# Weights and distances joined to the stages around them in a two-layer decoder

### What is the reference?

```python
x = _layernorm(x + _L0_attn_ref(x, ...))                      # self-attention, 16 heads
x = _layernorm(x + _L0_xattn_ref(x, ctx_1024, ...))           # cross attention to 77 rows
x = _layernorm(x + _L0_ffn_ref(x, ...))
x = _layernorm(x + _L1_attn_ref(x, decay, Wq, Wv, Wg, Wo, ...))  # retention
x = _layernorm(x + _L1_xattn_ref(ctx_1024, x))                # alignment
x = _layernorm(x + _L1_ffn_ref(x, ...))

# inside _L0_xattn_ref
q = (xn @ w_q).reshape(B, SQ, 16, 64)
kv = context @ w_kv
out = (softmax(q * SCALE @ k.T) @ v).reshape(B, SQ, INNER) @ w_out + b_out
return out * jnp.tanh(gate[0])

# inside _L1_attn_ref
state = _decay_scan(v, decay)
y = layernorm(q * state) * silu(x @ Wg.T)
return y @ Wo.T

# inside _L1_xattn_ref, for each batch
D = sqrt(maximum(aa + bb - 2.0 * (a @ b.T), 0.0))             # 77 x 1024 distances
R = _dtw_cost(D)                                              # then backtrack and sum
```

### What does the change do?

The keys of the self-attention (`Ks`) lie in the memory of `XT`, where the raw cross weights were loaded before. The self-attention's last groups issue the loads of those weights into keys that are done with; the output weights are loaded in the cross-weight stage. The products for VW run over batches 0 and 1 and then over 2 and 3; the reload of VW for a pair of batches is issued when that pair is stored, and the cross attention waits for it batch by batch. The second part of the first feed-forward issues the loads of the retention's weights. The distance stage is gone: the retention does block n-1's products in step n, ScalarE squares and clamps, roots are taken in groups of two blocks (the last two singly) and refined in three VectorE passes instead of four, and the store and load of a batch follow. The alignment stage itself is not changed.

```diff
-        Ks = sb("Ks", [P, NG, GH, S], BF16)
+        Ks = env.XT[:].rearrange("p c n -> p (c n)").bitcast(BF16).rearrange("p (g h n) -> p g h n", g=NG, h=GH)
...
+                raw = env.cross_raw
+                sp.dma_start(raw.context, A["ctx_1024"].rearrange("b k c -> k b c")).then_inc(raw.loaded, 16)
+                sp.dma_start(raw.gate[:], A["L0_xattn_gate"].partition_broadcast(P)).then_inc(raw.loaded, 16)
+                sp.dma_start(raw.bo, A["L0_xattn_b_out"].rearrange("(o n) -> o n", o=1)).then_inc(raw.loaded, 16)
+                with nc.allow_non_contiguous_dma(reason="a column per partition"):
+                    for k, name in enumerate(("L0_xattn_ln_gamma", "L0_xattn_ln_beta")):
+                        sp.dma_start(env.x_gb[:, k, :], A[name].rearrange("(c p) -> p c", p=P)).then_inc(raw.loaded, 16)
+                sp.wait_ge(t_done, GH * NS * (GROUPS - 2))
+                sp.dma_start(raw.wkv, A["L0_xattn_w_kv"].rearrange("(c p) n -> p c n", p=P)).then_inc(raw.loaded, 16)
+                sp.wait_ge(t_done, GH * NS * (GROUPS - 1))
+                sp.dma_start(raw.wq, A["L0_xattn_w_q"].rearrange("(c p) n -> p c n", p=P)).then_inc(raw.loaded, 16)
                 sp.wait_ge(nm_loaded, 48 * GROUPS)
...
+class CrossRaw:
...
+        flat = env.XT[:].rearrange("p c n -> p (c n)")
...
+        self.wkv = flat[:, 0:4 * INNER].rearrange("p (c n) -> p c n", c=CH)
+        self.wq = flat[:, 4 * INNER:6 * INNER].rearrange("p (c n) -> p c n", c=CH)
+        self.wo = flat[:, 6 * INNER:8 * INNER].rearrange("p (m n) -> p m n", n=D)
+        small = env.ctx3[:].rearrange("k b t c -> k (b t c)").bitcast(F32)
+        self.context = small[:, 0:B * D].rearrange("k (b c) -> k b c", b=B)
+        self.bo = small[0:1, B * D:B * D + D]
+        self.gate = ctx.enter_context(nc.sbuf_tensor("gate", [P, 1], F32))
+        sem = ctx.enter_context(semaphores(nc, "x3_"))
+        self.loaded, self.wo_loaded = sem("loaded"), sem("wo_loaded")
+        self.vw_in = [sem(f"vw_in{b}") for b in range(B)]
...
-                + [("g", (h, c)) for h in range(HX) for c in range(CH)] + [("vw", (h, b)) for h in range(HX) for b in range(0, B, 2)])
+                + [("g", (h, c)) for h in range(HX) for c in range(CH)] + [("vw", (h, b)) for b in range(0, B, 2) for h in range(HX)])
...
+        def load_vw(queue, b0, stored):
+
+            for slot in vw_out:
+                queue.wait_ge(slot, 16 * stored // 4)
+            queue.wait_ge(bo_out, 16 * B)
+            for b in range(b0, b0 + 2):
+                queue.dma_start(env.VW[:, b, 0:KC - 1, :], vw_d[b, 0:(KC - 1) * P, :].rearrange("(k p) n -> p k n", p=P)).then_inc(raw.vw_in[b], 16)
+                queue.dma_start(env.VW[0:HK + 1 - (KC - 1) * P, b, KC - 1, :], vw_d[b, (KC - 1) * P:, :]).then_inc(raw.vw_in[b], 16)
...
-                sp.dma_start(cr[:], A["ctx_1024"].rearrange("b k c -> k b c")).then_inc(loaded, 16)
-                sp.dma_start(wq, A["L0_xattn_w_q"].rearrange("(c p) n -> p c n", p=P)).then_inc(loaded, 16)
...
-                sp.wait_ge(loaded, 128)
+                sp.dma_start(wo, A["L0_xattn_w_out"].rearrange("(m p) n -> p m n", p=P)).then_inc(raw.wo_loaded, 16)
...
-                for slot in vw_out:
-                    sp.wait_ge(slot, 16 * 2 * HX // 4)
-                sp.wait_ge(bo_out, 16 * B)
-                for b in range(B):
-                    sp.dma_start(env.VW[:, b, 0:KC - 1, :], vw_d[b, 0:(KC - 1) * P, :].rearrange("(k p) n -> p k n", p=P)).then_inc(vw_in, 16)
-                sp.dma_start(env.VW[0:HK + 1 - (KC - 1) * P, :, KC - 1, :], vw_d[:, (KC - 1) * P:, :].rearrange("b p n -> p b n")).then_inc(vw_in, 16)
-                sp.wait_ge(vw_in, 16 * (B + 1))
+                load_vw(sp, 2, 2 * HX)
...
                     ins.then_inc(kept[parity], 1)
+                    if n == first["vw"] + HX + 5:
+                        load_vw(engine, 0, HX)
...
-                act.wait_ge(loaded, 128)
+                act.wait_ge(raw.loaded, 112)
...
+                    if n == first["vw"]:
+                        pe.wait_ge(raw.wo_loaded, 16)
...
                 def weigh(n, u, chunks):
                     if chunks[0] == 0:
                         pe.wait_ge(p_kept, 3 * n + 2)
+                        if n % TB == 0:
+                            pe.wait_ge(env.cross_raw.vw_in[n // TB], 32)
...
+                @block.sync
+                def _(sp):
+                    env.retention_raw.load(nc, sp, A)
...
+    def load(self, nc, sp, A):
+        for k, name in enumerate(("Wv", "Wq", "Wg", "Wo")):
+            sp.dma_start(self.W[:, :, k, :], A["L1_attn_" + name].rearrange("(m p) c -> p m c", p=P)).then_inc(self.loaded, 16)
+        with nc.allow_non_contiguous_dma(reason="a column per partition"):
...
+        Dr = env.room[0:KV, 10 * D:18 * D].rearrange("p (u n) -> p u n", u=2)
...
+        D2 = env.room[0:KV, 0:4 * D].rearrange("p (u n) -> p u n", u=2)
+        inv = sb("inv", [KV, 2, BLK])
+        GROUPS_D = ((0, 1), (2, 3), (4, 5), (6,), (7,))
...
-                for k, name in enumerate(("Wv", "Wq", "Wg", "Wo")):
-                    sp.dma_start(W[:, :, k, :], A["L1_attn_" + name].rearrange("(m p) c -> p m c", p=P)).then_inc(loaded, 16)
...
+                sp.dma_start(context, A["ctx_1024"].rearrange("b k c -> k b c")).then_inc(ctx_in, 16)
                 weights.load(sp, A)
...
-                pe.wait_ge(loaded, 16 * 22)
+                pe.wait_ge(raw.loaded, 16 * 22)
...
+                sp.wait_ge(env.costs_blank, 16 * B)
+                for b in range(B - 1):
+                    sp.wait_ge(measured, b + 1)
+                    store(b, 0, CHUNKS)
+                    sp.wait_ge(sent, 32 * (b + 1))
+                    load(b)
+                sp.wait_ge(measured, B)
+                store(B - 1, 0, BLK // W5)
+                sp.wait_ge(measured, B + 1)
+                store(B - 1, BLK // W5, CHUNKS)
+                sp.wait_ge(sent, 32 * (B - 1) + 48)
+                load(B - 1)
...
+                def refine(g):
+
+                    first, many = GROUPS_D[g][0], len(GROUPS_D[g])
+                    b, u = first // 2, first % 2
+                    squares = D2[:, u:u + many, :]
+                    rough_inv = inv[:, u:u + many, :]
+                    roots = Dr[:, b % 2, u * BLK:(u + many) * BLK].rearrange("k (i n) -> k i n", i=many)
+                    dve.wait_ge(rough, g + 1)
+                    if 2 <= b and u == 0:
+                        dve.wait_ge(sent, 32 * (b - 1))
+                    step = Steps(dve, refining, 2, g)
+                    step.then(dve.tensor_tensor(roots, squares, rough_inv, ALU.mult))
+                    step.then(dve.scalar_tensor_tensor(out=rough_inv, in0=roots, scalar=-1.0, in1=rough_inv, op0=ALU.mult, op1=ALU.mult))
+                    dve.scalar_tensor_tensor(out=roots, in0=rough_inv, scalar=3.0, in1=roots, op0=ALU.add, op1=ALU.mult).then_inc(measured, 1)
...
+                def split_context(half):
+
+                    step = Steps(dve, ctx_parts, 4, half)
+                    rows, parts = context[:, 2 * half:2 * half + 2, :], env.ctx3[:, 2 * half:2 * half + 2, :, :]
+                    if half == 0:
+                        dve.wait_ge(ctx_in, 16)
+                    step.then(dve.tensor_copy(parts[:, :, 0, :], rows))
+                    step.then(dve.tensor_tensor(small, rows, parts[:, :, 0, :], ALU.subtract))
+                    step.then(dve.tensor_copy(parts[:, :, 1, :], small))
+                    step.then(dve.tensor_tensor(parts[:, :, 2, :], small, parts[:, :, 1, :], ALU.subtract))
...
@@ -1977,6 +2085,8 @@
                     if not last:
                         scan(n + 1, 1 - half)
                     gate(n)
+                    if n in (3, 5, 7):
+                        refine((n - 3) // 2)
...
                     weights.quantise(dve, 2 * n + 1)
+                    if n == 0:
+                        split_context(0)
+                        split_context(1)
 
                 halves(dve, step)
+                refine(3)
+                refine(4)
 
...
+                def clamp(m):
+
+                    act.wait_ge(d_done, m + 1)
+                    if m < 2:
+                        act.wait_ge(ctx_parts, 8)
+                    else:
+                        act.wait_ge(measured, m // 2)
+                    act.activation(D2[:, m % 2, :], ps[0:KV, 0, :], ACT.Relu, bias=aa[:, m // 2:m // 2 + 1]).then_inc(clamped, 1)
+
+                def square(m):
+
+                    act.wait_ge(tail.xkept, 4 * m + 4)
+                    if m >= 1:
+                        act.wait_ge(d_done, m)
+                    act.activation(sq, env.XT[:, :, BLK * m:BLK * m + BLK], ACT.Square).then_inc(sq_done, 1)
+
+                def root(g):
+
+                    first, many = GROUPS_D[g][0], len(GROUPS_D[g])
+                    squares, rough_inv = D2[:, first % 2:first % 2 + many, :], inv[:, first % 2:first % 2 + many, :]
```

(139 more changed lines are left out.)

102 lines of the change are left out of this document (removed).

### What does the profiler show before the change?

One profiled execution on the slowest core, in us unless ns is written; L12 is line 12 of the kernel. 1 busy time (PEld: TensorE's weight loads), 2 busy tenths in 40 slices (PEclk: granted clock), 3 DMA queues, 4 the chain that ended last, 5 costly groups with the idle time before them and its releaser, 6 DMA issues. The chain is left out here.

```text
span 2268.3 us, 28803 instructions
## 1 busy us (share of the span) xinstructions
PE 1858.0 (82%) x8960; PEld 1080.6 (48%) x8960; DVE 1618.1 (71%) x4025; ACT 1062.9 (47%) x2736; POOL 640.7 (28%) x958
## 2 busy tenths in 40 slices
PE   6699999999985589999989989796886400399997
PEld 3244444544433356676644434574453200276775
DVE  4677767768832368888754888664886699689996
ACT  1366666667661255655623877341112500145443
POOL 5023133141110011221100540242333102367765
PEclk8799999999997899999989999898997755699999
DMA  8416144054002510000000000004000300100000
GB/s 198 65 37 106 30 78 85 9 99 71 2 1 80 179 43 1 1 1 1 1 1 0 0 0 0 1 0 104 1 0 6 69 0 0 35 13 15 17 15 19
DMA packets 57016, 78.53 MB, mean 35 GB/s; under 512 B 21294, under 2 KB 46245, under 8 KB 53157
## 3 DMA queue, kind: packets, MB, share of 16 engines
q1 hardware_dynamic: 54553, 76.36, 15.6%
q10 hardware_dynamic: 2316, 0.40, 0.1%
HBM read 49.28 MB, written 27.06 MB: 34 GB/s over the span
## 5 line engine op out<-in xcount | busy, mean ns | idle before, releaser
L540 DVE TENSOR_REDUCE nm<-banks 128x1 f32<-128x512 f32 (+3 forms) x608 | 368.7, 655 | 143.8 <-PE banks L734 118.4
L480 ACT ACTIVATE PT<-banks 128x512 f32<-128x512 f32 (+3 forms) x768 | 345.2, 493 | 205.1 <-PE banks L747 191.8
L747 PE MATMUL banks<-Qs,Ks 99*128 99x512 bf16 (+3 forms) x768 | 249.5, 331 | 23.7 <-DMA Qs<-nmT 13.3
L1724 PE MATMUL banks<-XT,wguT 128*128 128x512 f32 x576 | 253.8, 604 | 8.5 <-ACT room L1716 5.0
L730 PE MATMUL banks<-Ks,Qs 96*128 96x512 bf16 (+3 forms) x768 | 235.8, 338 | 19.9 <-DVE nm L540 10.9
L1177 ACT ACTIVATE Pr<-banks,nmx 128x77 f32<-128x77 f32 x512 | 158.7, 328 | 86.9 <-DVE nmx L1049 86.6
L412 POOL TENSOR_SCALAR_AFFINE_SELECT PT<-PT 128x512 f32<-128x512 f32 x128 | 81.2, 635 | 390.8 <-ACT PT L480 390.8
L1724 PEld LDWEIGHTS banks<-XT,wguT 128*128 128x128 f32 x576 | 111.4, 194 | 148.8 <-issue 133.5
L762 PE MATMUL banks<-PT,V 128*32 128x512 f32 (+3 forms) x1536 | 163.7, 498 | 0.1
L747 PEld LDWEIGHTS banks<-Qs,Ks 99*128 99x128 bf16 x768 | 73.6, 98 | 185.6 <-ACT PT L480 121.9
L2520 PE MATMUL banks<-wguT,h_xqT 128*128 128x352 f32 x512 | 159.1, 464 | 0.1
(11 more groups left out here) (349 smaller groups left out, 3770.1 us busy)
## 6 DMA issues: line engine op xcount, KB each, us to landing
parts_d<-part SPq DMA_DIRECT2D x96, 128.0 KB, 2.4
Qs<-parts_d SPq DMA_DIRECT2D x96, 128.0 KB, 5.3
Ks<-parts_d SPq DMA_DIRECT2D x16, 384.0 KB, 9.8
vw_d<-room SPq DMA_DIRECT2D x32, 154.0 KB
VW<-vw_d SPq DMA_DIRECT2D x4, 1152.0 KB
X<-in_x_dram SPq DMA_DIRECT2D x4, 1024.0 KB, 10.8
Ks<-parts_d SPq DMA_DIRECT2D x16, 256.0 KB, 6.3
out_dram<-vt_xo SPq DMA_DIRECT2D x32, 128.0 KB, 1.7
```

Source lines behind the costliest of these rows:

```text
L480: act.activation(PT[:, K % 3, h, 0:n], scores_at(G, k, h)[:, 0:n], ACT.Exp, scale=HD0 ** -0.5).then_inc(exp_done, 1)
L540: dve.tensor_reduce(out, a, AX.X, ALU.max, negate=True).then_inc(s_maxed, 1)
L747: mm = pe.matmul(o[:, 0:q1 - q0], Ks[0:ROWSM, G % NG, h, j * P:(j + 1) * P], Qs[0:ROWSM, G % NG, h, q0:q1], start=True, stop=True)
L1724: mm = pe.matmul(ps[:, m, :], env.wguT[:, c, k, m * P:(m + 1) * P], env.XT[:, c, BLK * b:BLK * b + BLK], start=c == 0, stop=c == CH - 1)
```

### How long did it take before?

| what | us |
|---|---|
| median of three runs | 2270.49 |
| lowest and highest | 2265.48, 2274.6 |
| profiled execution, its own time | 2270.0 |
| its span | 2268.3 |
| TensorE busy in the span | 1858.0 (82%) |
| VectorE busy | 1618.1 (71%) |
| ScalarE busy | 1062.9 (47%) |
| GpSimd busy | 640.7 (28%) |

### Did it help?

Faster: a run takes 2.6% less time than it did.

| | before | after |
|---|---|---|
| median of the runs, us | 2269.62 (4 runs) | 2211.29 (4 runs) |
| lowest and highest | 2265.48, 2274.6 | 2207.39, 2213.31 |
| ratio, 95% interval | | 0.9736 [0.9714, 0.9757] |
| span of the profiled execution | 2268.3 | 2211.6 |

A forecast was written before the change was run, and what follows sets the result against it. Stages follow one another with a barrier each, so every engine's idle stretch between two is paid in full. Four parts, 15 + 12 + 12 + 14 = 53 us off 2270, gave 2217 us, range 2197 to 2238.

The forecast's parts named there:

- Cross weights loaded during the self-attention: Before the cross-weight stage: ScalarE's 16.1 us wait for transfers goes, as they land during the last self-attention groups; 15 us off.
- The values times output weights (VW) reloaded by batch pair: Before the cross attention: TensorE's 24.5 us idle shrinks, half of VW loading beside the second half of products; 12 us off.
- Retention weights loaded ahead: At the retention's start: TensorE's 13.1 us wait for the weights goes; 12 us off.
- Distances joined to the retention: Between retention and alignment: about 70 us become 27, 42 off; work moved into the retention adds 16 and 12, net 14.
- 16 us for TensorE: In the retention: seven blocks of distance products add 2.3 us each, after TensorE's gate wait hides some; 16 us added.
- 12 for VectorE and ScalarE: In the retention: VectorE takes refinement and the context's parts, ScalarE more table loads; 12 us added.

### Why was the prediction right, and which sizes it missed?

The forecast was 2217 us, and 53 us of gain in four parts; 2211 and 58 were measured.

- *Cross weights loaded during the self-attention: 15 us.* Measured 14.8: from the last product with V to the first transpose 37.4 us became 22.6. The wait for the transfers, 16.1 us, was what stood in the way, beside the end of the self-attention and a barrier that stay.
- *The values times output weights (VW) reloaded by batch pair: 12 us.* This term was mis-sized; 6.9 were measured. The wait before the cross attention did shrink, by 13.3 us, but the part before it, up to the last product for VW, grew by 6.4. I had named the sharing of the transfer engines and given it too little: while the first pair is loaded, ScalarE spends 6.7 us issuing and the evictions of the products wait for the stores, 22.5 and 22.1 us on the two engines where it was 14.0 and 10.7. With the reload of the first pair issued after all stores instead, the products took 8.2 us less and SyncE's issuing 7.9 us more, and the cross attention's first tile was turned after the same 80.6 us, counted from the first transpose of the cross weights. So reloading beside the stores is worth nothing here. What was gained is, by the traces, the wait of 6.9 us for the reload's landing at the end of the stage, which a wait for each batch at its first use made needless in both; the same stretch differed by up to 2 us between kernels that share its code, and no kernel was run with this wait alone put back. How much of the 8.2 us is ScalarE's issuing and how much slower stores was not separated.
- *Retention weights loaded ahead: 12 us.* Measured 11.3; TensorE's wait of 13.1 us became 1.6.
- *Distances joined to the retention: 42 us off, 28 us added.* The first was right: 67.6 us from the last block to the alignment became 23.6, 44.0 off. The second was too large: the loop grew by 17.9 us in the changed kernel, and by 15.4 in the kernel with this change alone. Both of its terms, 16 us for TensorE and 12 for VectorE and ScalarE, were too dear, and adding them was wrong. The products were priced at 4.2 us a block from the old distance stage, where TensorE ran in part at its lower clock (mean 660 ns each, at a granted clock of 0.91 of full speed between 1743 and 1780 us); in a step of the loop at full clock the eight of a block take 3.4 us. TensorE's wait for the gated values, of 1.8 us, was filled with them, as I had said, so a step with products alone grew by 1.3 us where I had 2.3. The first refinement pass was priced by a mean of 1122 ns for 512 columns, which mixes eight instructions from 678 to 2114 ns; in the loop a pass over two blocks took 1.22 us. And a step that has both is as long as the longer of the two paths, not as their sum: it grew by 3.0 us (20.5 to 23.5), by 3.0 again with half of the products (those of ones and squares) left out, and by 1.3 with one refinement pass of three.

The main cause of the measured outcome is this last part. The kernel before with the distances joined alone, and all loads left as they were, took 2241.5 us against 2268.9, 27.4 of the 58 us: a stage with its own start, its own first load and eight rounds of product, root and refinement shrank to the round of one block (43.3 us off), and the seven others cost 15.4 us inside a loop in which TensorE waited 1.8 us a step for the gate. Those 15.4 us are, added up as an estimate from the steps of the traces, 1.3 us in each of three steps with products alone, 3.0 in each of two with products and refinement, 4.0 in the one with products and the splitting of the context, and 1.5 in the last. So neither engine sets the growth alone. TensorE does in the steps with products alone (busy 20.4 of 21.8 us). VectorE does in the steps with the refinement or the context's parts, which stayed as long with half of the products left out. With two of three refinement passes left out for six blocks the loop took 194.0 us, against 198.5 and 198.8 in two kernels with all passes; 3.7 us of this lie in the two steps that became shorter by it, and 1.5 in a step in which TensorE's clock did not fall to 1.2 GHz this time. The changed kernel's own 201.0 us hold 2 to 3 us of such falls.

The three loads moved ahead or past a wait give the other half: 33.0 us by the stretches of the traces before and after, and 30.2 us between the kernel with the distances joined alone and the changed kernel, which has them too. None of the three was run alone.

The two missed sizes have opposite signs, 5 too much for VW and 12 too little for the distances, and partly cancelled. That the forecast's total is nearer than its parts is luck.

### What carries over to other kernels?

Moving a stage's work into a neighbouring loop costs the growth of the engine that sets each step, not the sum of what each engine gets: take it per step, as the larger of the two (here 1.3 us with products alone, and 3.0 with the refinement, with all of the products or with half). Price a piece by how it will run in the loop: a mean from its old stage can hold a lower clock or other delays of that stage. A stage boundary is worth the wait of whichever engine gets to the barrier last; look at the queue engine too, for here SyncE came last, after 3.7 or 11.6 us of issuing, and ending the products 8.2 us earlier did not bring the cross attention's first tile forward. Where a wait for landing can be put at the first use, take it out of the stage's end: here 6.9 us.

### What did the runs show of the hardware?

The reload of one batch is issued as a transfer of 1152 KB and one of 81 KB. Where SyncE issued all four pairs in a row, the first pair held it for 0.4 and 0.5 us and the small one of the last pair, with the others under way, for 3.3 us. Where ScalarE issued two pairs, its last small one held it for 3.9 us, and it evicted nothing for 6.3 us. The Trainium skill ("DMA: Bandwidth & Descriptors", "Issuing engines are not separate DMA queues") says that starting transfers from several engines saves only sequencer time, usually small beside the transfer. The traces agree that it saved SyncE's time alone: 3.7 us of issuing instead of 11.6, and the cross attention's first tile came after the same 80.6 us from the first transpose of the cross weights. Small this time was not, with 11.6 us for eight transfers.

In the distance stage of before, the passes of VectorE over 512 columns that read two operands from on-chip memory took 0.69 us, but 1.72 to 2.27 us in the four cases in which they began while GpSimd squared a block. In the changed kernel ScalarE does the squaring, and a pass over twice the columns took 1.22 us. No run has the one without the other.

Without the products of ones and squares in seven blocks TensorE's mean clock over the retention was 0.91 of full speed, against 0.93 to 0.95 in the five other profiled executions, so that experiment's total shows less than its blocks at full clock. With one execution of each it is not shown that the missing work lowered the clock, nor that leaving out two of three refinement passes kept it up.
